# An attention and expert block: routing of a batch placed earlier in its iteration, weight subtractions begun with the first chunk, drain products reordered

## The diff under test

On TensorE the gate of a batch goes before the maximum's turns, into a bank of its own for batches 2 and 3; its turned rows go ahead of the values of the next batch but one, and the ranks into their middle. VectorE's routing is cut in two, so that other work stands between the halves, and the probabilities come ahead of the positions. ScalarE copies the turned rows before it normalises, and the last batch's second normalisation moves to it from VectorE. The first chunk of weights is rounded and subtracted ahead of GpSimd's normalisation. SyncE reads the first tile's row number before it waits for the sends. The table of tiles is made two iterations earlier. In the drain the last products of w3 are reordered on TensorE and ScalarE and use two banks in turn.

```diff
+        def gate_in(b):
+            return 7 if b < 2 else 4
+        def y_in(t):
+            return UP if t in (NT - 3, NT - 1) else Y
-        TABLE_AT = (2, 3, 4, 6)
+        TABLE_AT = (0, 1, 2, 4)
@@ sync
             sp.wait_ge(first_ready, 2)
+            at = sp.value_load(rb_a[0:1, 0:1], min_val=0, max_val=E * CAP)
             for b in range(2):
                 sp.wait_ge(routed[b], 16 * J * K2)
@@ gpsimd
-            refine1(2, B, 3)
-            normalise1(2)
-            normalise1(3)
...
+                    if j == 2 and 1 <= b < B - 1:
+                        row_to(b + 1)
...
+            weights_lo(0)
+            refine1(2, B, 3)
+            normalise1(2)
+            normalise1(3)
             for b in range(2):
                 row_to(b)
-            for n in range(2 * NCH):
+            for n in range(1, 2 * NCH):
                 weights_lo(n)
-            send(0)
-            send(1)
-            for b in range(2, B):
-                row_to(b)
+            for b in range(B):
                 send(b)
@@ scalar
             qk_round(0, 1)
+            weights_hi(0)
             ht_take(1)
             guess1(2, B, 3)
-            weights_hi(0)
-            for b in range(B + 2):
...
+            weights_hi(1)
+            for b in range(B + 1):
+                if b == 2:
+                    weights_hi(7)
+                if b >= 2:
                     h2t_take(b - 2)
...
                     exps(b)
+                if b == 0:
+                    weights_hi(2)
                 if b + 2 < B:
                     ht_take(b + 2)
...
+                if b >= 2:
+                    h2_take(b - 2)
+                    gap_exp(b - 2)
+                if b >= 1:
                     normalise2(b - 1)
...
+            h2t_take(B - 1)
+            xt_round(0)
+            h2_take(B - 1)
+            xt_round(1)
+            gap_exp(B - 1)
...
+            act.wait_ge(m_s, NT - 1)
+            bias_g(NT - 1)
+            weight(NT - 4)
+            st_take(NT - 2)
+            weight(NT - 3)
+            silu(NT - 1)
+            st_take(NT - 1)
+            weight(NT - 2)
+            weight(NT - 1)
@@ vector, the loop over the batches
-                if b + 1 < B:
+                if b < 2:
                     v_take(b + 1)
-                if 2 <= b < B + 2:
-                    logits_take(b - 2)
-                if b == B - 1:
-                    positions(b - 2)
-                    probs(b - 2)
-                    first_tiles()
+                if b >= 2:
+                    logits_begin(b - 2)
+                if b == B:
+                    refine2_begin(B - 1)
+                    refine2_end(B - 1)
+                if b >= 2:
+                    logits_end(b - 2)
+                if b == 2:
+                    v_take(B - 1)
+                if b == B + 1:
+                    expert.load(0)
+                    xt_rest(0)
+                    xt_rest(1)
                 if b < B:
                     dve.wait_ge(total_ready, b + 1)
                     vec.reciprocal(rinv[:], psum[:, 6, tiny:tiny + 1]).then_inc(rinv_ready, 1)
-                if b == 2:
+                if b >= 2:
+                    probs(b - 2)
                     positions(b - 2)
-                    probs(b - 2)
+                if b == B - 1:
+                    first_tiles_begin()
+                if b == B:
+                    first_tiles_end()
@@ tensor
+                    if (b, j) in ((2, 3), (3, 2)):
                         rank(b - 2)
+                    if (b, j) == (3, 3):
+                        turn_x2(b - 1)
...
                 expert.load(1)
+                pe.wait_ge(logits_ready, B)
                 turn_rows(0)
                 turn_rows(1)
+                rank(B - 1)
                 up(0)
...
+            for b in range(B):
+                scores(b)
+                if b >= 2:
                     turn_x2(b - 2)
                 if b + 1 < B:
                     project_qk(b + 1, 0)
                     project_qk(b + 1, 1)
...
+                if b == B - 1:
+                    gate(b - 2)
+                turn_max(b)
+                if b == 1:
+                    turn_x(B - 1)
+                if b == 2:
+                    gate(b - 2)
+                spread_max(b)
...
                 if b >= 2:
-                    gate(b - 2)
...
                     turn_h2(b - 2)
...
+                values(b)
...
+            gate(B - 2)
+            turn_h2(B - 2)
+            rank(B - 2)
+            turn_x2(B - 1)
+            gate(B - 1)
+            turn_h2(B - 1)
+            first_steps()
...
+                if i < NT and has(i - 4):
+                    down(i - 4)
+                if i == NT:
+                    down(NT - 4)
+                    down(NT - 3)
+                if i > NT:
+                    down(i - 3)
```

More of the change, by code:

```diff
@@ L254, in adaln_block @@
         logits_ready = sem("logits_ready")
+        topi_ready = sem("topi_ready")
         member_ready = sem("member_ready")
@@ L269, in adaln_block @@
         spare_stored = sem("spare_stored")
+        cmp_ready = sem("cmp_ready")
         first_ready = sem("first_ready")
@@ L403, in _ @@
                         load_y(b)
-                start = rb_a[0:1, t:t + 1] if t < EARLY else rb[0:1, t - EARLY:t - EARLY + 1]
-                at = sp.value_load(start, min_val=0, max_val=E * CAP)
+                if t >= 1:
+                    start = rb_a[0:1, t:t + 1] if t < EARLY else rb[0:1, t - EARLY:t - EARLY + 1]
+                    at = sp.value_load(start, min_val=0, max_val=E * CAP)
                 if t >= XR:
@@ L673, in _ @@
             qk_round(0, 1)
+            weights_hi(0)
             ht_take(1)
             guess1(2, B, 3)
-            weights_hi(0)
-            for b in range(B + 2):
-                if 2 <= b <= B:
+            weights_hi(1)
[3 more added lines that the diff above has]
+                if b >= 2:
                     h2t_take(b - 2)
-                if 1 <= b <= B:
+                if b >= 1:
                     guess2(b - 1)
+                if b == 1:
+                    weights_hi(4)
                 if b + 1 < B:
@@ L684, in _ @@
                     qk_round(b + 1, 1)
-                if b == 2:
-                    weights_hi(6)
                 if b < B:
                     exps(b)
+                if b == 0:
+                    weights_hi(2)
                 if b + 2 < B:
                     ht_take(b + 2)
[L691 to L694, removed]
+                if b == 0:
+                    weights_hi(3)
                 if b == 1:
@@ L698, in _ @@
                     h2_take(b - 2)
[L699 to L704, removed]
-                    gap_exp(b - 2)
+                    gap_exp(b - 2)
+                if b >= 1:
+                    normalise2(b - 1)
+                if b == 1:
+                    weights_hi(6)
+            h2t_take(B - 1)
[3 more added lines that the diff above has]
+            gap_exp(B - 1)
             nc.scalar.preload_act_table_set("silu_and_others")
@@ L719, in _, with st_take, silu @@
             act.wait_ge(g_cleared, 1)
-            for i in range(NT + 4):
+            def st_take(t):
+                act.wait_ge(m_st_ps, t + 1)
+                ac(st[:, t % 2], psum[:, ST, 0:F], ACT.Copy).then_inc(m_st, 1)
+            def silu(t):
+                act.wait_ge(m_g_ps, t + 1)
+                ac(s, psum[:, G, 0:F], ACT.Silu).then_inc(m_s, 1)
+            for i in range(NT + 1):
                 if has(i - 2):
@@ L724, in _ @@
                     bias_g(i - 2)
-                if has(i - 5) and i - 5 < NT - 4:
+                if has(i - 5):
                     weight(i - 5)
@@ L733, in _ @@
                 if has(i - 3):
-                    act.wait_ge(m_st_ps, i - 2)
-                    ac(st[:, (i - 3) % 2], psum[:, ST, 0:F], ACT.Copy).then_inc(m_st, 1)
+                    st_take(i - 3)
                 if has(i - 2):
[L737 to L740, removed]
+                    silu(i - 2)
+            act.wait_ge(m_s, NT - 1)
[7 more added lines that the diff above has]
+            weight(NT - 1)
             for b in range(B - 1):
@@ L812, in v_take, with logits_begin @@
                                   over_j(ga, b), ALU.mult).then_inc(v_ready, 1)
-            def logits_take(b):
+            def logits_begin(b):
                 dve.wait_ge(logits_ps_ready, b + 1)
                 blocks = slice(b * J, b * J + J)
-                vec.tensor_tensor(logits[:, blocks], psum[:, 7, 0:J * E].rearrange("p (j e) -> p j e", e=E),
+                vec.tensor_tensor(logits[:, blocks], psum[:, gate_in(b), 0:J * E].rearrange("p (j e) -> p j e", e=E),
                                   gate_b[:].unsqueeze(1).to_broadcast([P, J, E]), ALU.add).then_inc(logits_ready, 1)
@@ L822, in logits_take, with logits_end @@
                 done(ins)
+                vec.tensor_tensor(gap[:, blocks], topv[:, blocks, 1], topv[:, blocks, 0], ALU.subtract) \
```

(53 more changed lines are left out.)

## What the kernel has to compute

```python
x = L0_attn_x                                   # (4, 512, 128)
h = _layernorm(x) * (1 + ca) + sa
q, k, v = h @ Wq + bq, h @ Wk + bk, h @ Wv + bv
scores = where(causal, q @ k.T / sqrt(128), -1e30)
e = exp(scores - max(scores, axis=(-2, -1)))    # one maximum and one sum for a batch
x = x + ga * ((e / sum(e, axis=(-2, -1))) @ v)
h = _layernorm(x) * (1 + cb) + sb
logits = h @ gate_w + gate_b                    # 8 experts
topv, topi = top_k(logits, 2)
probs = softmax(topv)
for e in range(8):
    we = sum(probs * (topi == e))
    z = (h @ w1[e] + b1[e]) * (h @ w2[e] + b2[e])
    out += we * (silu(z @ wg[e] + bg[e]) @ w3[e] + b3[e])
x = x + gb * out
```

## The kernel as it stood

| | us |
|---|---|
| median of 3 runs | 199.52 (196.56 to 200.04) |
| the profiled execution | 197.97 |
| its span | 196.2 |
| TensorE busy (PE) | 162.2 |
| VectorE busy (DVE) | 135.1 |
| ScalarE busy (ACT) | 119.3 |
| GpSimd busy (POOL) | 110.3 |

### One profiled run, no edit

How to read it: one execution, slowest core, us unless ns; L and a number is a source line. 1 busy time by engine, 2 the same in 40 slices (tenths; PEclk the granted TensorE clock), 3 DMA queues, 4 the chain that set the end, 5 groups by cost and what they waited for, 6 DMA issues and landing times.

```text
span 196.2 us, 4485 instructions
## 1 busy us (share of the span) xinstructions
PE 162.2 (83%) x1027; PEld 132.8 (68%) x1027; DVE 135.1 (69%) x474; ACT 119.3 (61%) x304; POOL 110.3 (56%) x161
## 2 busy tenths in 40 slices
PE   3889999998695627999399999999999999997400
PEld 1644858486594515778299898999989999996200
DVE  1777382768578745789546877778877888872495
ACT  5146859694543323367358888888887888886300
POOL 7242999986777767775323544445544555555410
PEclk9999999999757555699969999999999999999965
DMA  4995836897111124432221221212212541040045
GB/s 150 212 322 156 251 107 203 255 383 246 54 55 46 50 78 100 112 109 83 57 54 40 58 56 56 57 54 57 54 48 57 179 141 28 28 136 14 7 147 174
DMA packets 30383, 21.96 MB, mean 112 GB/s; under 512 B 3194, under 2 KB 29189, under 8 KB 30358
## 3 DMA queue, kind: packets, MB, share of 16 engines
q1 hardware_dynamic: 26502, 16.65, 29.7%
q0 software_dynamic: 2272, 4.24, 6.6%
q10 hardware_dynamic: 1584, 0.79, 1.3%
HBM read 15.78 MB, written 6.34 MB: 113 GB/s over the span
## 4 chain that ended last, share of the span: by engine, by line
PE 67%; DVE 8%; DMA 8%; issue 5%; POOL 4%; ACT 4%; SPq 2%; DVEq 0%; POOLq 0%
PE psum L1340 8%; PE psum L1090 5%; PE psum L1329 5%; PE psum L1092 5%; PE psum L1091 5%; PE psum L1319 5%; PE psum L1331 5%; PE psum L1330 5%; PE psum L1181 4%; PE psum L1310 4%; POOL xs_rows L533 4%; PE psum L1155 4%; PE psum L1236 2%; DMA wmod<-in_L_wmod_dram 2%; DMA xg<-xs_rows 2%
## 5 line engine op out<-in xcount | busy, mean ns | idle before, releaser
L549 POOL DMA_INDIRECT y_rows<-y,xg x39 | 44.4, 1138 | 52.5 <-ACT y L715 51.4
L533 POOL DMA_INDIRECT xs_rows<-rows,pos_i x32 | 31.3, 978 | 12.1 <-issue 8.2
L902 DVE TENSOR_TENSOR h2t<-psum,rec 128x512 f32<-128x512 f32 x39 | 27.0, 692 | 15.9 <-PE psum L1092 15.6
L1329 PE MATMUL psum<-rec,zt_hi 128*128 x78 | 25.8, 331 | 0.9 <-ACT psum L709 0.9
L1340 PE MATMUL psum<-rec,st 128*128 x156 | 24.4, 279 | 0.9 <-DVE y L1074 0.9
L475 POOL TENSOR_TENSOR rec<-raw,rec 128x256 fp32r<-128x256 f32 x32 | 22.0, 724 | 1.0 <-ACT rec L623 1.0
L738 ACT ACTIVATE ht<-psum 128x256 f32<-128x256 f32 x39 | 15.0, 385 | 11.4 <-PE psum L1331 11.1
L1331 PE MATMUL psum<-rec,zt_hi 128*128 x78 | 21.9, 281 | 0.0
L1330 PE MATMUL psum<-rec,zt_lo 128*128 x78 | 21.9, 281 | 0.0
L1340 PEld LDWEIGHTS psum<-rec,st 128*128 128x128 f32 x156 | 21.0, 193 | 1.3 <-issue 1.3
L1090 PE MATMUL psum<-rec,xt 128*128 x39 | 19.9, 509 | 1.1 <-DVE h2t L902 1.1
(11 more groups left out here) (192 smaller groups left out, 369.1 us busy)
## 6 DMA issues: line engine op xcount, KB each, us to landing
xg<-xs_rows SPq DMA_DIRECT2D x39, 65.0 KB, 1.9
raw<-in_L_ffn_w_dram SPq DMA_DIRECT2D x8, 256.0 KB, 4.6
raw<-in_L_ffn_wg_dram SPq DMA_DIRECT2D x4, 512.0 KB
rec<-in_L_ffn_b_dram SPq DMA_DIRECT2D x2, 1024.0 KB, 7.0
raw<-y_rows SPq DMA_DIRECT2D x3, 512.0 KB, 4.1
x<-in_L_attn_x_dram SPq DMA_DIRECT2D x4, 256.0 KB, 4.6
rec<-in_L_ffn_w_dram SPq DMA_DIRECT2D x2, 512.0 KB, 6.3
rec<-in_L_ffn_bg_dram SPq DMA_DIRECT2D x1, 1024.0 KB, 10.6
```

The source lines that it names most:

```text
L533: nc.gpsimd.indirect_dma_start(xs_rows, bass.IndirectOffsetOnAxis(pos_i[:, n:n + 1].bitcast(U32), axis=0), rows[:, b % 2, j, k], None).the ...
L549: nc.gpsimd.indirect_dma_start(y_rows, bass.IndirectOffsetOnAxis(xg[:, t % XR, AT_TO:AT_TO + 1].bitcast(U32), axis=0), y[:, t % YR], None, ...
L902: vec.tensor_tensor(x12[:], psum[:, UP], b12, ALU.add).then_inc(m_x12, 1)
L1329: mm(acc, hi, w_hi, start=False, stop=False, skip_group_check=True)
```

## Timing with the edit

The edit saved 4.1% of the run time.

The changed kernel takes 189.34 us (median of 4 runs, 189.22 to 190.57) against 199.29 us before (median of 4, 196.56 to 200.04): ratio 0.9586, 95% interval 0.9464 to 0.9709. The execution that was profiled took 189.34 us against 197.97 us, and its span is 187.6 us against 196.2 us. What follows accounts for these 8.6 us; the rest of the difference of the medians is the spread of the kernel before, whose runs lie up to 3.5 us apart.

The account below looks back on a forecast made before the run. Ahead of the expert loop GpSimd was taken as the bound, subtracting weights, then sending 32 row groups. Gains of 3.8 + 2.5 + 1.4 = 7.7 us of 199.5 us gave 191.8 us, between 188.0 and 197.0 us.

Parts of the forecast that it names:

- the three places of the gain: Earlier first send, 3.8 us; table of later tiles and sooner last send, 2.5 us; drain, 1.4 us.
- the table of tiles, made two iterations earlier: Later tiles: SyncE waited 2.5 us for the table, TensorE behind it; with the sooner last send, 2.5 us gained.
- The rival: Tenth tile, table-alone run: earlier sends removed the wait, so no change, ratio 1.00, tile still near 97.5 us; no chance given.
- The earlier start: Ahead of the expert loop: first send 3.8 us earlier, sends keep their pace, first rows' fetch moves by as much.
- two ends: Before the first send: GpSimd's subtractions should end near 43 us, batch 0's data should come near 44 us.
- The drain: Kernel's end: last tile's bias no longer behind a weighting; 1.4 us back from the third last scatter's 1.83 us gap.
- The strongest way to the other side: First tile starts no sooner, waiting for last batch's logits; only table and drain pay, 195.6 us; no chance given.

## Review

### Why the prediction was right, and which of its terms were not

The forecast was 191.8 us, in a range of 188.0 to 197.0, and faster; the kernel took 189.34 us against 199.29 us. The direction and the three places of the gain were right, and the sum of the forecast, 7.7 us, is near the 8.6 us between the two profiled executions. But two of its three terms were mis-sized, in opposite directions, by about 2 us each, so it is in part luck that the sum comes so near.

**The main cause is the table of tiles, made two iterations earlier.** The forecast gave 2.5 us for it, the wait of SyncE for VectorE's last table instruction. With the table alone moved, the kernel before fell by 4.1 us (ratio 0.9797 to it); with the table alone put back, the changed kernel rose by 4.9 us (from ratio 0.9586 to 0.9844). In the traces the last tile's rows move by 5.1 us in both. The wait itself was worth about what was forecast: TensorE stood idle 2.8 us before the tenth tile, and the tile comes 2.9 us sooner with the table alone moved. What the forecast left out is what came behind the wait: TensorE's granted clock fell from 1.00 to 0.50, from 2.4 to 1.2 GHz, from 99.0 us to about 102.4 us, and the next two tiles took 4.03 and 2.84 us instead of the 2.4 us that a tile takes at the full clock (2.43 and 2.41 with the table alone moved). That is 2.0 us more, and it was to be read in the trace of before. With the table put back in the changed kernel a gap of 2.7 us and a stretch at 0.50 behind it were there again. So the step that failed is the price of this wait: the forecast put it at the gap alone. The Trainium skill, on the page "TensorE: Matmul & The Clock Gate", section "What's actually happening", says that this clock is gated by how busy the engine has been, with these two levels; the trace agrees, with a fall behind a gap of 2.8 us.

The rival was that the sends of the later batches, which also end sooner, took the wait away. It falls: with the table alone moved the sends are as late as before (the first at 48.22 us), and the wait is gone.

**The earlier start was forecast at 3.8 us; it is 2.4 us at the first tile and about 2.0 us at the last** (the last tile's rows at 163.37 us, against 165.35 us in the kernel before with the table alone moved). The forecast rested on two ends: GpSimd's subtractions, with 2.75 us taken out of their queue, were to end near 43 us, and batch 0's data was to come near 44 us. The first held, the subtractions ended at 42.69 us. The second is the step that failed: VectorE finished batch 0's positions only at 45.78 us, so GpSimd stood idle 3.62 us and sent 1.75 us sooner than before, not 3.8 us. Nor was it the shorter queue of GpSimd that paid. With the whole weights part undone and the routing left in its new place, the subtractions ended at 46.50 us again, and the kernel took 189.57 us, 0.2 us more than the changed one and within the spread of its runs. So the early first chunk is worth next to nothing in the time, and the start's gain is left to the routing, by 1.3 us at the first send, and to SyncE, which the forecast had not counted: the first tile's row number is read before the sends have landed, and the fetch is issued 0.2 us behind the landing instead of 1.0 us. These two shares are read from the traces; no run undoes either alone. Before the change the two ends, of the subtractions at 46.4 us and of the routing at 47.1 us, lay so close together that moving one could gain only as much as the other moved.

Most of the 1.8 us by which batch 0's positions were late has a cause that a run shows. In batch 0's routing a subtraction of 128 by 4 elements on VectorE took 1.60 us, where the same line takes 0.17 us for the other batches; it ended as GpSimd's last subtraction did. With the last chunk's subtractions left out it took 0.17 us, the first send came 1.44 us sooner counted from the same point of attention, and the time fell to 188.03 us. The page "SBUF — State Buffer" of the Trainium skill, section "Who interferes with whom", states that a VectorE instruction with two inputs in the buffer contends with a GpSimd instruction that reads it. The section "SBUF: two separate sides" of that page of the Trainium skill adds that the one that starts first has the shared ports for its whole instruction. The trace agrees that it is held back, but it was held back 1.43 us, longer than one of GpSimd's subtractions, which followed each other every 0.69 us; why it did not get in between two of them is open.

**The early chunk and the earlier roundings of ScalarE hang together.** With only the chunk put back, and ScalarE's roundings left early, the kernel took 191.87 us, 2.5 us more than the changed one. The load of wg goes over the first chunk, so it was issued 7.1 us later; ScalarE stood 1.89 us for it ahead of the projections of the next batch, and TensorE's clock fell to 0.50 for the 4.6 us that followed 33.0 us. So the two moves have to be undone together, and undone together they cost 0.2 us.

**The drain was forecast at 1.4 us and measured at 1.2 us.** With its old order back the kernel took 190.55 us, and 1.7 us more passed from the last tile's rows to the last scatter. The step held: the last tile's bias no longer stood behind a weighting (TensorE's wait of 0.9 us for it came back with the old order), and the scatters closed up.

**The strongest way to the other side did not come about.** It was that the first tile's rows now wait for the logits of the last batch, so that the first tile would start no sooner than before. Those logits were done at 68.5 us, and the rows were turned at 70.35 us after a wait of 0.9 us for their fetch, which was the later of the two.

Left open are the shares of the routing and of SyncE's earlier read in the start's gain, and why GpSimd's stream of subtractions held VectorE for more than one of them.

### What to carry to other kernels

A wait of a few microseconds on TensorE is to be priced with the tiles behind it: read their lengths and the granted clock in the trace of before, not only the gap (here 2.9 us of wait and 2.0 us of half clock). An engine that looks full up to the moment of an event need not be what the event waits for; look for the second condition that is met within a microsecond of it, since the gain stops there. And two moves that are tied through a buffer (a load over a chunk, and the engine that reads the load) are to be undone together when they are tested.

### What the runs showed that was not expected

A small VectorE subtraction with both inputs in the buffer was held 1.43 us by GpSimd's stream of subtractions, over more than one of them, in the changed kernel, and 1.3 us in the runs with the table and with the drain put back. With the weights part undone the same line took 0.55 us instead of 0.17 us, and three others of the same routing took 0.64, 0.62 and 0.43 us instead of 0.23, 0.19 and 0.17 us. That the length of the hold depends on where in the stream the instruction falls would fit this; no run tests it.

TensorE's clock did not fall during the 2.8 us in which it stood still: the first 1.5 us of work behind the gap still ran at 1.00, and the half clock came then, from 99.0 to about 102.4 us, while the engine was busy.
